# Batch 1's layer 1 in a two-layer mixture kernel: the norm applied behind the projection, the gate put into the last expert's down weights, and a new order of steps

## What was changed

- For batch 1, the gate is multiplied into the last expert's down weights (POOL, once batch 0's experts are through), and h2 is gated and added to x_a before the last expert is done. The last expert's sum then gives x_b at once.
- For batch 1, PE turns x_b itself, without the norm. ACT scales it by (1 + ca) and PE projects it. The norm follows behind the projection: qkv = rstd * projected + q_add, where q_add = -mean * rstd * QMEAN + q_row, and QMEAN and QROW are the products of (1 + ca) and of sa with the projection's weights, made by two new matmuls. DVE does q and k, ACT scales v by rstd, and DVE adds q_add's part to v later.
- One down product of batch 1 stands ahead of its last gate and up chunk.
- The stirring: 40 products in ten steps become 6 behind the row products, 6 behind the turn, and 18 behind the projection.
- The orders of all four engines are new, at the front too. Behind the experts, PE does six D steps first; POOL takes D's rstd before all of C's units; ACT may do other steps between pairs of C's roots.

```diff
-WARM, KEEP, STIR = 24, 10, 10
+WARM, KEEP, STIR = 24, 10, 6
...
 TENSOR_ORDER = (
-    "PAPPPAPAAPPAAWAAPAABAAABABAAAAAABAAAAKPAAPAAABBAABBAAABBABABBABBABABBABABBBBBBCABBBABBBBBBABBABKBBKB"
-    "KBWKKKKKKKKKKKKKKKKBKWBKKKKKKKKKKKKBWKKBKKKKKKKKKKKKKKKKKKKKKKKKKKKKKKKKKKKKKKKKKDCKKKCKCKKKKWKKKKKK"
-    "KKKKKKCKKCKCKKCKKKKKKKCKKKCCKKKKKCCKKKKCKKKKKKKKKFFFCCFFDCFDDCCCCFFFFDDDDCCDDDCDCCDDDDDCDDDCDDDCDDDD"
-    "DDCCDD"
+    "PPPBAKPAPAABPPPCAAABABAAAAAAAAAAAAAAAPAAAAPBBAABBAAABBABAABAABBBAABBBBABAWBBBBBBBBABBABBBBBABBAKKBBB"
+    "BKKKWKKKKKKKKKBDKKBKKKKKKKKKKKKKKBKKKBKKKKKKKKKWKKKKKKKKKKKKKKKKKKKKKKKKKKKKKKKKKKKCWKCKCKKKKKKKKKKK"
+    "KKKKKCKKKKCKCKWKKKCKKKCKCKKKCCKKKKKKKKCKKKKCKKKKKDDDDDDCCDCCDDDDDDCCCDCCDDCDDCCDDDDCDDDCDDDCDDDDDCDC"
+    "DD"
 )
 VECTOR_ORDER = (
-    "AKPAAPBABPPPBABAAAAAAAPPAAAAAAAAAAAAACAAAAAAAPBPBBPBBBPBWBBBBBBABBBBBBABAAABABDBBABBABABAAAAAAAAAABC"
-    "DAAABABBBBKAKAABAABAAKAKBWABAKKBAKBKKBBWKBWKKKBBBKBKWKKKKBKKKKKKKKBKKKBKWKBBBBKBKKKBBKKWKBBBKKWKBKKK"
-    "CCKKCKKBKKCCKKCKKCCKKKKKCKCCCKKCKKCWKKKKKKKKKKKKKKKKKCKCCKDDDCCCCCDDDDDDDDDCCDCDCCDCDCDDCCCCDCDDDDCD"
-    "DCDDCCCCDCCCDDDDDDCCCDDDDDDDDDDDCDCDD"
+    "PAPPAAABBPBPBAAAPAAAAAAAAPAABWADBAAAAAAAAAAAAAABPBPBBBPBBBBCPBCBBABBBABBBAABABABBBBABBAAAAAAAAAAABAA"
+    "ABAAAAABKABBBKAADKBABBABAKKBABABKBKKKBKKBKKKBBKKKKBKKKBBBBKKKWKWBWKKWBKKKKBKKKKKKKBBBBKBKKKBKKKKKKCK"
+    "CBCBKKKKWWCCKCKKCKCCKKKCCKKWCKKKKKCKCKKKKKKWKKKKKKKKKKKDDCCCDDDDDDDDDDDDDCCCDCDCCCCCCDDCDCDCCCCDCDDD"
+    "DCDDCDDCCCCDCCCDDDDDDCCCDDDDDDDDDDDCDCDD"
 )
 SCALAR_ORDER = (
-    "PGAPAKAAGAGGPBAAPBPBBAAAAABAAABGBAAAAGAGGAGBBGBGBBGABBBBBBBABKKBKKAKKKKKKKBKKDKGGKGKKKBGCKKKKKKGKKKK"
-    "KKKKKBKKKKKKCCKCKKKKKKKCKKCKKKKCKKCKCKKCKCKKCCKKKCCDCCDDCCCDDCDCCDDDDDDDDDDDDCDDDDCDDCDCDDCCDDD"
+    "APBPAADAAPBPBAABGGGGPAAAABABAABGAGAGAAAACGGABBBGBBBBABBBBGBKBAKBKKAKKKKKBGKKKGKKKKKGBKKKKKGKGKKKKKGK"
+    "KKKKKKBKKKKKKCKCCKKKKCKKKKKCKKKCKKCCKKKKCKCKKKCCKCDCDCDDCCDCCCCCDDCCDDDDDDDDDDDDCDDDDCDDCDCCDDCDDD"
 )
 GPSIMD_ORDER = (
-    "PGAPBABPPPPGPGPPPGPPGGDGGGAAGGGABBBCGGGGGCCCCDCCCCCCCCCDDDDDDDDDDDDCD"
+    "PGBAPABPPDPPPCGPGPPGPGGGGGAAGAGBBGBGGGGGDCDCCCCCCCCCCCCDDDDDDDDDDDDCD"
 )
...
+        q_row, q_add = probs[1][:, 0, 0:3 * P], probs[1][:, 1:1 + NT, 0:3 * P]
...
+        QROW, QMEAN = bank[5][:, 0:3 * P], bank[6][:, 0:3 * P]
...
+        unnormed = signal("unnormed", 2)
+
+        def mixed(i):
+
+            return expert_added(i, NE) if i == B - 1 else x_b_ready(i, 1)
...
         def pool_c(pool, i):
 
+            if i == B - 1:
+                yield
+                pool.wait_ge(*expert_done(0, NE))
+                pool.wait_ge(prep["rows"], B)
+                own = w_down[:, NCH - CH:NCH, :]
+                pool.tensor_tensor(own, own, rows[:, i, GB0:GB0 + 1, :].to_broadcast([P, CH, P]), ALU.mult)\
+                    .then_inc(prep["down_gated"], 1)
             yield
...
+
+            yield
+            act.wait_ge(prep["brow_pe"], B + 1)
+            act.activation(q_row, QROW, ACT.Copy).then_inc(prep["brow"], 1)
+            yield
+            act.wait_ge(*xt_ready["c"](i, 1))
+            act.activation(h_t[i][:, :], SCORE[i][0][:, 0:T], ACT.Identity, scale=modcols[:, i, 1, 1:2])\
+               .then_inc(h_ready["c"].of(i), 1)
+            for t in range(NT):
+                yield
+                act.wait_ge(*unnormed(i, 2))
+                act.activation(v_aug[i][:, t, :, 0:D], SCORE[i][t][:, 256:384].rearrange("p (h d) -> p h d", h=H),
+                               ACT.Identity, scale=rstd[i][:, t:t + 1]).then_inc(qkv_copied[1].of(i), 1)
+
         def act_start(act, i, n):
 
-            yield
-
-            act.wait_ge(prep["modcols"], max(i, n) + 1)
-            act_turned(act, i, "ac"[n], SCORE[i][0][:, 0:T], modcols[:, i, n, 1:2], modcols[:, i, n, 0:1], h_t[i][:, :])
-            yield
-            yield from act_qkv(act, i, n)
+            if n and i == B - 1:
+                yield from act_start_unnormed(act, i)
+            else:
+                yield
+
+                act.wait_ge(prep["modcols"], max(i, n) + 1)
+                act_turned(act, i, "ac"[n], SCORE[i][0][:, 0:T], modcols[:, i, n, 1:2], modcols[:, i, n, 0:1], h_t[i][:, :])
+                yield
+                yield from act_qkv(act, i, n)
             yield
 
...
                 if i == 0 and 2 * burst + 2 == RING:
 
                     units = range(RING)
-                yield
                 for u in units:
+                    if u % 2 == 0:
+                        yield
                     act.wait_ge(*squared(i, u + 1))
                     act.activation(ratio[i][:, u % RING, :], ratio[i][:, u % RING, :], ACT.Abs_reciprocal_sqrt,
...
-            pe.wait_ge(loads["early"], 16)
-            pe_turn(pe, i, s)
-            yield
-            pe.wait_ge(*h_ready[s](i, 1))
-            pe.wait_ge(prep[("wqkv0", "wqkv1")[n]], 1)
+        def pe_start_unnormed(pe, i):
+
+            turned = SCORE[i][0]
+            yield
+            pe.wait_ge(*hidden_ready(i, NCH))
+            pe.wait_ge(prep["brow"], B)
+            pe.matmul(QMEAN, modcols[:, i, 1, 1:2].to_broadcast([P, P]), w_qkv1[:, :], start=True, stop=True,
+                      skip_group_check=True)
+            pe.matmul(QROW, modcols[:, i, 1, 0:1].to_broadcast([P, P]), w_qkv1[:, :], start=True, stop=True,
+                      skip_group_check=True).then_inc(prep["brow_pe"], 1)
+            yield
+            pe_stir(pe, SCORE[i][1])
+            yield
+            pe.wait_ge(*mixed(i))
+            for t in range(NT):
+                last = pe.transpose(turned[:, t * P:(t + 1) * P], x_b[i][:, t, :], identf[:, :])
+            last.then_inc(xt_ready["c"].of(i), 1)
+            yield
+            pe_stir(pe, SCORE[i][1])
+            yield
+            pe.wait_ge(*h_ready["c"](i, 1))
             for t in range(NT):
                 if t:
                     yield
-                pe.matmul(SCORE[i][t][:, 0:wide], h_t[i][:, t * P:(t + 1) * P], w[:, :], start=True, stop=True)\
-                    .then_inc(qkv_done[n].of(i), 1)
+                pe.matmul(SCORE[i][t][:, 0:3 * P], h_t[i][:, t * P:(t + 1) * P], w_qkv1[:, :], start=True, stop=True)\
+                    .then_inc(qkv_done[1].of(i), 1)
+            for _ in range(3):
+                yield
+                pe.wait_ge(*unnormed(i, 2))
+                pe_stir(pe, QMEAN)
+
+        def pe_start(pe, i, n):
+
+            if n and i == B - 1:
+                yield from pe_start_unnormed(pe, i)
+            else:
+                s = "ac"[n]
+                w = (w_qkv0, w_qkv1)[n]
+                wide = (512, 384)[n]
+                yield
+                pe.wait_ge(loads["early"], 16)
+                pe_turn(pe, i, s)
+                yield
+                pe.wait_ge(*h_ready[s](i, 1))
+                pe.wait_ge(prep[("wqkv0", "wqkv1")[n]], 1)
+                for t in range(NT):
+                    if t:
+                        yield
+                    pe.matmul(SCORE[i][t][:, 0:wide], h_t[i][:, t * P:(t + 1) * P], w[:, :], start=True, stop=True)\
+                        .then_inc(qkv_done[n].of(i), 1)
             yield
             pe.wait_ge(*stack_ready[n](i, 2))
             pe.wait_ge(loads["late"], 32)
...
             last.then_inc(yt_done[n].of(i), 1)
             if n == 1:
 
-                pe.wait_ge(*x_b_ready(i, 1))
+                pe.wait_ge(*mixed(i))
                 for t in range(NT):
...
                 banks = len(GU[i])
                 for c in range(NCH):
                     yield
+                    if i == B - 1 and c == NCH - 1:
+
+                        pe_down(pe, *divmod(down, NCH))
+                        down += 1
+                        yield
...
             if k == 0 and (i or e):
                 pe.wait_ge(*expert_added(i, e))
+            if k == 0 and i == B - 1 and e == NE - 1:
+                pe.wait_ge(prep["down_gated"], 1)
...
-        def pe_stir(pe):
+        def pe_stir(pe, dst):
 
             for _ in range(STIR):
-                yield
-                pe.wait_ge(*hidden_ready(B - 1, NCH))
-                for _ in range(4):
-                    pe.matmul(bank[6][:, 0:T], identb[:, :], maskb[:, :, :].rearrange("p k q -> p (k q)"),
-                              start=True, stop=True, skip_group_check=True)
+                pe.matmul(dst[:, 0:T], identb[:, :], maskb[:, :, :].rearrange("p k q -> p (k q)"),
+                          start=True, stop=True, skip_group_check=True)
...
 
         def dve_stats(dve, i, s, src, chain):
...
                 yield
-                dve.wait_ge(*x_b_ready(i, 1))
+                dve.wait_ge(*mixed(i))
             yield from dve_stats(dve, i, "ac"[n], src, chain)
-            yield
-            dve_norm(dve, i, "ac"[n], src)
-            yield
-            dve.wait_ge(*qkv_copied[n](i, NT))
+            if n and i == B - 1:
+                yield
+                dve.wait_ge(*rstd_ready["c"](i, 1))
```

(67 more changed lines are left out.)

## What the kernel has to compute

```python
# layer 0, end of the feed-forward part: comb holds two weights per token
for e in range(NUM_EXPERTS):
    g = einsum('th,ih->ti', t, gate_proj[e])
    u = einsum('th,ih->ti', t, up_proj[e])
    oe = einsum('ti,hi->th', silu(g) * u, down_proj[e])
    out = out + comb[:, e:e + 1] * oe
x = x + gb * (h + out)
...
# layer 1, start
h = layernorm(x) * (1 + ca) + sa
qkv = h @ w_qkv.T
scores = q @ k.T * scale + alibi; masked where the key is later
num = 0.5 * (1 + scores * rsqrt(1 + scores * scores)); probs = num / (sum(num) + eps)
x = x + ga * ((probs @ v) @ w_out.T)
h = layernorm(x) * (1 + cb) + sb
x = x + gb * (h @ W.T + one low-rank expert per token)
```

## Where the time went without the edit

| | us |
|---|---|
| median of 3 runs | 220.06 (219.89 to 222.53) |
| profiled execution, its own time | 218.92 |
| its span, slowest core (core 6) | 217.2 |
| spans of the eight cores | 214.5 to 217.2 |

### One profiled run, no edit

The page is one execution under the profiler, slowest core; times in us unless marked ns, Lnnn a source line. Parts: engine busy times, 40 slices in busy tenths (PEclk is TensorE's granted clock), DMA queues, the critical chain, the costliest instruction groups (busy, mean ns, idle before and its releaser), DMA issues.

```text
span 217.2 us, 4448 instructions; the slowest of 8 cores (214.5 to 217.2 us)
## 1 busy us (share of the span) xinstructions
PE 188.3 (87%) x1688; PEld 153.2 (71%) x1697; DVE 145.6 (67%) x444; ACT 109.2 (50%) x251; POOL 67.6 (31%) x91
## 2 busy tenths in 40 slices
PE   7985895799759999999999999999997896898664
PEld 5863763476435679999998999999995555464542
DVE  3237589958883678865457784758356688778763
ACT  2024652488029553326342334444879388996152
POOL 8810799514247300316220010000002621443011
PEclk9998599999997999999999999999999699999885
DMA  5999311101510500002000000000000000000001
GB/s 129 279 311 340 128 48 48 53 0 52 144 50 6 142 0 5 0 0 77 23 0 3 0 3 2 2 3 0 3 0 0 3 0 0 3 0 5 2 0 48
DMA packets 4853, 10.37 MB, mean 48 GB/s; under 512 B 608, under 2 KB 2016, under 8 KB 4704
## 3 DMA queue, kind: packets, MB, share of 16 engines
q1 hardware_dynamic: 4832, 10.09, 15.9%
HBM read 9.82 MB, written 0.26 MB: 46 GB/s over the span
## 4 chain that ended last, share of the span: by engine, by line
PE 61%; DVE 19%; ACT 7%; DMA 4%; issue 3%; SPq 2%; POOL 1%; another core or an unknown queue 0%; POOLq 0%; DVEq 0%; ACTq 0%
PE bank L951 13%; PE bank L928 8%; PE bank L929 7%; PE bank L930 7%; DVE negmax L1265 4%; PE bank L690 4%; DMA x_in<-in_L_attn_x 4%; PE bank L818 3%; DVE probs L1418 2%; PE bank L767 2%; PE bank L771 2%; PE bank L710 2%; PE bank L835 1%; ACT w_down L596 1%; POOL probs L444 1%
## 5 line engine op out<-in xcount | busy, mean ns | idle before, releaser
L641 ACT ACTIVATE silu_g<-bank 128x256 f32<-128x256 f32 x64 | 24.4, 386 | 41.5 <-PE bank L930 40.4
L1372 DVE TENSOR_TENSOR hidden<-silu_g,bank 128x256 f32<-128x256 f32 x64 | 26.0, 418 | 20.7 <-ACT silu_g L641 20.5
L928 PE MATMUL bank<-tt_hi,gu_hi 128*128 128x256 f32 x128 | 39.5, 308 | 0.5 <-DVE hidden L1372 0.4
L929 PE MATMUL bank<-tt_lo,gu_hi 128*128 128x256 f32 x128 | 35.8, 279 | 0.0
L930 PE MATMUL bank<-tt_hi,gu_lo 128*128 128x256 f32 x128 | 35.7, 279 | 0.0
L951 PE MATMUL bank<-w_down,hidden 128*128 128x128 f32 x256 | 34.4, 276 | 0.1
L951 PEld LDWEIGHTS bank<-w_down,hidden 128*128 128x128 f32 x256 | 31.4, 191 | 0.8 <-issue 0.5
L444 POOL TENSOR_SCALAR_AFFINE_SELECT probs<-probs 128x256 f32<-128x256 f32 (+1 forms) x24 | 13.1, 553 | 57.5 <-DVE probs L1418 57.5
L497 POOL TENSOR_TENSOR gu_lo<-ratio,gu_hi 128x512 fp32r<-128x512 f32 x16 | 20.2, 1277 | 24.6 <-ACT gu_hi L648 24.4
L928 PEld LDWEIGHTS bank<-tt_hi,gu_hi 128*128 128x128 f32 x128 | 24.2, 189 | 1.8 <-issue 1.0
L929 PEld LDWEIGHTS bank<-tt_lo,gu_hi 128*128 128x128 f32 x128 | 24.2, 189 | 0.2
(11 more groups left out here) (248 smaller groups left out, 392.9 us busy)
## 6 DMA issues: line engine op xcount, KB each, us to landing
ratio<-in_gu SPq DMA_DIRECT2D x16, 256.0 KB, 2.9
w_down<-in_L_ffn_down_proj SPq DMA_DIRECT2D x1, 2048.0 KB, 16.4
probs<-in_wd SPq DMA_DIRECT2D x3, 512.0 KB, 5.7
late<-in_late SPq DMA_DIRECT2D x1, 679.5 KB, 9.9
ratio<-in_wmod_b SPq DMA_DIRECT2D x1, 640.0 KB, 12.1
x_in<-in_L_attn_x SPq DMA_DIRECT2D x2, 128.0 KB, 6.8
out<-x_a SPq DMA_DIRECT2D x2, 128.0 KB, 1.8
ratio<-in_wmod_a SPq DMA_DIRECT2D x1, 128.0 KB, 5.3
```

Source lines behind the costliest of these rows:

```text
L641: act.activation(silu_g[:, c % 2, :], GU[i][c % len(GU[i])][:, 0:T], ACT.Silu).then_inc(silu_done.of(i), 1)
L928: pe.matmul(dst, gu_hi[:, n, c, :], tt_hi[i][:, :], start=True, stop=False, skip_group_check=True)
L929: pe.matmul(dst, gu_hi[:, n, c, :], tt_lo[i][:, :], start=False, stop=False, skip_group_check=True)
L1372: dve.tensor_tensor(hidden[:, (i * NCH + c) % HIDDEN, :], silu_g[:, c % 2, :], GU[i][c % len(GU[i])][:, T:2 * T], ALU.mult).then_inc(hidde ...
```

## Timing with the edit

New time over old: 1.0259, so slower.

The changed kernel takes 225.0 us (224.65 to 227.77, 4 runs) against 219.97 (219.3 to 222.53, 4 runs): a ratio of 1.0259, 95% interval 1.0208 to 1.031. It is 5 us slower; 216.4 was forecast. All ratios here leave out the executions in which the cores of one die, or of both, ran at a lower granted clock and took longer than the rest: five of ten of the kernel with the new front alone, one of four each of those with the keys ahead and with the down product behind, and one of thirteen of one set of the kernel before; the medians beside them are of all executions. The profiled execution took 224.65 us; its cores span 220.5 to 222.9 us.

The account below looks back on a forecast made before the run. The prediction took the kernel, where the change acts, as bound by the latency of a chain over several engines. The split 4.7 us earlier, three quarters counted as 3.6 us: 220.1 less 3.6 gives 216.4 us, range 213.8 to 220.4.

Parts of the forecast that it names:

- the head start: Batch 1's split of q and k, behind the experts' last down products: forecast to start near 171.0 us, 4.7 us earlier.
- x_b came 0.7 us after the downs: Behind the last downs: with only the expert's sum of 0.61 us left, x_b forecast at 165.9 us instead of 168.7.
- the turn started without the norm: PE's turn of batch 1's x_b: forecast to start near 167.0 us instead of 171.9, no longer waiting for the norm.
- both branches: Ahead of batch 1's split: turn, copy and projection forecast to end at 170.3 us, statistics, batch 0's probs and q_add near 170.0.
- three quarters of the head start arrive at the end: From the split to the kernel's end: 3.6 us of the 4.7 counted as kept, since both batches share busy ACT and DVE.
- The down product ahead of the last chunk leaves PE's sum as it is; the downs end near 165.1.: Batch 1's last expert: moving one down product ahead was to cost nothing; downs still end near 165.1 us.
- the rival: Batch 0's postponed units make ScalarE the limit, the front order costs a microsecond; head start waited away, 221 us; no separate chance.

## Looking back

### Why the prediction was wrong: the head start came, and three costs met it

**What held.** The forecast was that VectorE's split of batch 1's q and k would start 4.7 us earlier, counted from the end of the experts' down products. It did: 5.8 us behind the last down product instead of 10.9 on the median core. x_b came 0.7 us after the downs, the turn started without the norm, and both branches (projection, and statistics with q_add) ended 4.84 us behind the downs, where 5.2 and 4.9 were forecast. A part of the match is luck. The forecast has no term for TensorE's clock. In the kernel before, six of eight cores ran 3.4 us of this chain at the lower level, and they reached the split some 1.1 us later for it (at 10.6 to 11.1 us, against 9.7 on the two cores without it). The changed kernel ran the chain at the full clock on all eight, so at one clock the head start is 4.0 us. (Three quarters of 4.7 is 3.5, not the 3.6 that the forecast takes; it changes nothing.)

**The step that failed most: "three quarters of the head start arrive at the end".** None did. Batch 1's first square on ScalarE starts 21.0 us behind the experts instead of 19.75, and the whole stretch takes 50.6 us instead of 48.7. So the 5.1 us gained up to the split were all gone by the key copies (18.3 us against 17.8) and 1.25 us more by the first square. The first reason is an order, and an experiment shows it: ScalarE's copies of batch 1's keys stood behind three steps for batch 0 whose scores came late, as PE waited for VectorE to free their PSUM banks; ScalarE was idle for 3.17 us in one piece, in the last 2.6 of them with the keys spread and waiting. With the two copies moved ahead and nothing else, the stretch took 48.7 us, 1.9 less, and the kernel 223.05 us (ratio 1.0112).

But even then the head start is worth nothing: 48.7 us is what the old kernel had. What follows on the reason for that is worked out from windows, and no experiment shows it. I had looked at how busy ScalarE and VectorE are from batch 1's first square on. The stretch to look at was the one before it, in which the head start has to be spent. The windows from the last down product to batch 1's first square, before and after (length, busy time and number of instructions of PE, PEld, DVE, ACT, POOL; then clock, DMA share, GB/s):

```profile
165.10:184.80 19.70, 15.02 (x178) 10.19 (x179) 16.26 (x35) 13.53 (x28) 7.23 (x12) 0.91 0.00 1
```

```profile
169.60:190.40 20.80, 15.47 (x165) 9.29 (x168) 16.93 (x38) 14.00 (x29) 7.07 (x12) 0.93 0.00 1
```

and with the keys ahead, on a core that ran this stretch at the full clock:

```profile
170.10:188.50 18.40, 14.51 (x176) 9.34 (x178) 16.89 (x37) 13.96 (x28) 7.05 (x12) 1.00 0.00 1
```

The kernel before at the full clock is core 3:

```profile
164.67:183.27 18.60, 14.30 (x181) 9.20 (x179) 16.34 (x35) 13.40 (x28) 7.22 (x12) 1.00 0.00 1
```

VectorE had 16.26 us of work in 19.7 before, 3.4 us idle, and on core 3 16.34 in 18.6, 2.3 us idle: with this work ahead of the first square, a head start of 4 or 5 us could not fit in. The change put 0.6 to 0.7 us more into the stretch, and with the keys ahead 16.89 of 18.4 us are busy. At one clock the first square is thus 0.2 us earlier than before, of a head start of 4.0. With batch 0's units still ahead of batch 1's squares in ScalarE's order, this stretch comes close to VectorE's sum of work, not to a chain's latency. The 10.6 us before the split looked like latency because each step waited for another engine, while VectorE and ScalarE used the gaps for batch 0; taking the gaps away took batch 0's slots.

Behind the first square VectorE's work is the same (22.2 us), but the stretch to the end is 30.05 us with the keys ahead and 28.95 before. There the clock is a rival: with the keys ahead all eight cores had a further 3.4 us at the lower level, beginning 38.4 to 39.5 us behind the last down product. Before, core 6 alone had it, and it ended 1.0 us later than the five cores that otherwise had the same. Whether that stretch comes from the new orders or from the stirring (30 products now, 40 before) was not tried.

When batch 0's probs were put ahead of the split on VectorE, the split came 1.85 us later and the stretch took 52.6 us: batch 0 did not get ahead by it, because on ScalarE its roots stood behind a copy that waits for the split.

A rule of the Trainium skill, in "Perfetto Trace Analysis", section "Roofline", has a kernel with low matmul and low HBM utilization bound by latency. In the stretch in question the DMA share is 0.00 but PE is busy in 15.02 of 19.7 us, so only one half of that condition is met. What I read as latency was a stretch in which VectorE, at 16.26 us, was the busiest engine.

**"The down product ahead of the last chunk leaves PE's sum as it is; the downs end near 165.1."** The sum of work is the same, the waits are not. That product is the first of the last expert and waits for VectorE's sum of the expert before it. PE stood for 0.53 us ahead of the last chunk, and the last hidden part and its down product came later. The experts took 87.7 us instead of 86.8; with the product behind the last chunk again they took 86.9 on every core.

**The front was put at nothing in the sum.** It stood only in the rival (batch 0's postponed units make ScalarE the limit, the front costs a microsecond, 221 us). That rival had the sign right, but ScalarE was not the limit (busy in 14.00 of 20.8 us, and idle for 3.17 in one piece), and the front cost three times as much. The new front order puts batch 1's row products ahead of PE's spread of batch 0's queries and keys, batch 1's first projection inside it, and batch 0's key copies behind copies of batch 1. The spread starts 2.7 us after its input is complete on the median core, instead of 0.06. Batch 0's maxima start 4.1 us later, and the experts 3.05. The new front alone, on the kernel before, cost a ratio of 1.0071 (1.0016 to 1.0125), with the experts 2.4 us later. Putting back only those few steps brought the maxima to 28.2 us and the experts to 78.95, 2.3 earlier. The changed kernel with the whole old front order still began its experts 0.9 us later than the kernel before (79.1 against 78.2). The clock may be the reason: up to there TensorE had 5.5 us at its lower level before, 9.8 in the changed kernel and 10.2 with the old front order, and among the cores of one kernel 0.2 us go with each such us. No run held the order and changed the clock, and the cores of one execution differ by 2 us and more there.

**The main cause, outright.** The change gains 5.1 us up to batch 1's split, loses them again behind it and 1.9 us more; a new order at the front costs 3.05 us, and an early down product 0.9: 5.85 us in the profiled executions, 5.0 in the medians of the times. The 1.9 us are the place of two key copies in ScalarE's order. That the 5.1 us were lost is measured; that they were lost to VectorE's sum of work is argued from its windows, with the clock as a part of it. With the key copies ahead, the down product behind and the early steps of the front put back, the kernel took 220.25 us, a ratio of 0.9979 (0.9948 to 1.001) to the kernel before. Not tried: an order in which batch 1's squares go ahead of batch 0's last ones, which is where the gained time might yet be used, and the old stirring under the new orders.

### What to carry to other kernels

A chain that waits on other engines at every step is not yet free time: look at the windows of each engine over the stretch in which the head start must be spent, up to the next point where the order of two streams is fixed; its idle time there (2.3 to 3.4 us here, for a head start of 4 to 5) bounds the gain, as long as the other stream's work stays ahead of that point. When a step is moved earlier in one engine's order, move its followers on every other engine too, and check that nothing ahead of them waits for a bank or a product of the other stream. A step pulled ahead brings its waits with it, and they then hold what it was put before. Compare such stretches on cores with the same granted clock: here 1.1 us of a head start of 5.1 was the clock.

### What the runs showed of the hardware

An engine does not pass over an instruction that waits: ScalarE stood 3.17 us for a score of batch 0, in the last 2.6 of them with batch 1's keys spread and their copies behind that step in its order. PE stood 2.3 us for ScalarE's copy of batch 0's rows and then ran batch 1's row products, while batch 0's complete stack waited 2.0 us for its turn. The Trainium skill, in "Trainium Architecture — The Big Picture", section "Inside one NeuronCore", says that every engine has its own instruction stream and meets the others only through semaphores; both waits agree with that. What I had not expected is how far a delay shrinks on its way: 4.1 us at batch 0's maxima were 3.05 us at the experts, and 4.4 us won back there were 2.3.

What the lower clock costs depends on where it falls, by a comparison of cores that run the same program: with a stretch of 3.4 us at 1.2 GHz ahead of the split the kernel before reached the split 1.1 us later, and with one just ahead of batch 1's first square the kernel with the keys ahead reached that square 0.2 us later (18.66 against 18.45 us).
